# A window-attention and expert kernel: reordered tail, spare PSUM banks in the last two mixings, a separate output tile, and 24 products on constants

### Which function is being tuned?

```python
x = x + conv(ln_c(x), ...)       # roll by 3, windows of 7x7, 4 heads, roll back
t = x.reshape(B, H * W, C)
t = t + ffn(ln_t(t), ...)
# conv, per window and head:
qkv = xw @ w_qkv + b_qkv
attn = softmax((q * scale) @ k.T) + bias + mask
out = (attn @ v) @ w_proj + b_proj
# ffn, per token:
p = softmax(x @ router_w + router_b)
top_p, top_i = top_k(p, 2);  top_p = top_p / sum(top_p)
expert_out = einsum("bnd,edc->bnec", x, expert_w) + expert_b
out = sum over the two k of top_p[k] * expert_out[top_i[k]]
```

### What was edited?

The table `TAIL` gets another order: the projection and norm steps of unit 15 come ahead of most of the mixing of unit 14, and its `x2t`, `router` and `top2` steps come between that mixing's last steps. For units 14 and 15 the mixing takes turns with three banks, `ps_weight` and two quarters of `ps_win`, which attention no longer uses then; the second `y` and `x2t` of unit 15 go to a fourth. `final` writes to a new tile `xo`, from which the store reads, so that `final` waits for the store of the unit before and `residual` no longer waits for a store. Ahead of the routing transposes of unit 15, TensorE makes 24 products of constants, 128 x 512 in bf16, whose results are not used.

```diff
-TAIL = ((1, 1), (0, 3), (1, 1), (0, 1), (1, 1), (0, 2), (1, 1), (0, 1), (1, 1), (0, 5), (1, 1), (0, 6), (1, 1),
-        (0, 5), (1, 4), (0, 1), (1, 8), (2, 24))
+TAIL = ((1, 1), (0, 1), (1, 6), (0, 1), (1, 1), (0, 11), (1, 2), (0, 1), (1, 1), (0, 1), (1, 1), (0, 1), (1, 3), (0, 1), (1, 1), (0, 2), (1, 2), (0, 4), (2, 2), (1, 1), (2, 5), (1, 1), (2, 5), (1, 1), (2, 12))
...
+        xo = sb("xo", [ROWS, A, WS, C])
...
+        def weight_bank(w, fill):
+
+            spare = w.number is not None and w.number >= UNITS - 2
+            return (ps_weight, ps_win[:, 1, :], ps_win[:, 2, :])[fill % 3 if spare else 0]
+
+        def weight_free(w, fill):
+
+            return fill - 3 if w.number is not None and w.number >= UNITS - 2 else fill - 1
+
+        def token_bank(w, fill):
+
+            spare = w.number == UNITS - 1 and fill in (1, 3)
+            return ps_win[:, 3, :] if spare else ps_shared
...
-                for tile, dram in pieces(out, x2[w.par], w):
+                for tile, dram in pieces(out, xo, w):
...
-                nc.scalar.copy(x2t[:, c0:c1], ps_shared[:, 0:c1 - c0]).then_inc(token_drained, 1)
+                nc.scalar.copy(x2t[:, c0:c1], token_bank(w, 2 + i)[:, 0:c1 - c0]).then_inc(token_drained, 1)
...
             def residual(w, i):
...
-                        dve.wait_ge(out_stored, upto("out_stored", w.before(2)))
+                        dve.wait_ge(weight_drained, upto("weight_drained", w.before(2)))
...
             def final(w, i):
...
+                if i == 0 and w.has_before(1):
+                    dve.wait_ge(out_stored, upto("out_stored", w.before(1)))
...
+            def keep_awake():
+
+                for _ in range(24):
+                    mm(ps_win[:, 0, :], identb, const_bf16_tile[:, 0:512], start=True, stop=True)
...
+            def token_free(name, w, i):
+
+                if token_bank(w, (0 if name == "y" else 2) + i) is ps_shared:
+                    shared_free(name, w, i)
+                else:
+                    pe.wait_ge(probs_ready, upto("probs_ready", w))
...
             def wt_turn(w, _):
                 if w.has_before(1):
                     pe.wait_ge(weight_drained, upto("weight_drained", w.before(1)))
+                if w.number is not None and w.number >= UNITS - 2:
+                    pe.wait_ge(probs_ready, UNITS * per_unit["probs_ready"])
+                if w.number == UNITS - 1:
+                    keep_awake()
                 pe.wait_ge(top2_step, upto("top2_step", w))
...
-                    pe.wait_ge(weight_drained, upto("weight_drained", w, i))
-                    mm(ps_weight[:, 0:HALF], weight_sel[:, eh, a, :], wt[:, HALF * half:HALF * half + HALF],
+                    pe.wait_ge(weight_drained, upto("weight_drained", w, max(0, weight_free(w, 1 + i))))
+                    mm(weight_bank(w, 1 + i)[:, 0:HALF], weight_sel[:, eh, a, :], wt[:, HALF * half:HALF * half + HALF],
...
-                pe.wait_ge(weight_drained, upto("weight_drained", w, 16 + i))
-                turn_back(ps_weight, i).then_inc(weight_filled, 1)
+                pe.wait_ge(weight_drained, upto("weight_drained", w, weight_free(w, 17 + i)))
+                turn_back(weight_bank(w, 17 + i), i).then_inc(weight_filled, 1)
```

More of the change, by code:

```diff
@@ L890, in residual @@
                     if w.has_before(2):
-                        dve.wait_ge(out_stored, upto("out_stored", w.before(2)))
+                        dve.wait_ge(weight_drained, upto("weight_drained", w.before(2)))
                 nc.vector.tensor_tensor(
                     x2[w.par][:, :, k0:k1, :].rearrange("p j k c -> p k j c"),
-                    ps_shared[0:ROWS, 0:(k1 - k0) * 128].rearrange("p (k j c) -> p k j c", j=A, c=C),
+                    token_bank(w, i)[0:ROWS, 0:(k1 - k0) * 128].rearrange("p (k j c) -> p k j c", j=A, c=C),
                     x_kept[w.par][:, :, k0:k1, :].rearrange("p j k c -> p k j c"), ALU.add).then_inc(token_drained, 1)
@@ L965, in mix @@
                 tokens = x4[w.par][:, a, HALF * half:HALF * half + HALF]
-                nc.vector.tensor_tensor(tokens if eh else zt[:, a, :], ps_weight[:, 0:HALF], tokens,
+                nc.vector.tensor_tensor(tokens if eh else zt[:, a, :], weight_bank(w, 1 + i)[:, 0:HALF], tokens,
                                         ALU.mult).then_inc(weight_drained, 1)
@@ L971, in final @@
                 k0, k1 = (0, 4) if i == 0 else (4, 7)
+                if i == 0 and w.has_before(1):
+                    dve.wait_ge(out_stored, upto("out_stored", w.before(1)))
                 tokens = x2[w.par][:, :, k0:k1, :].rearrange("p j k c -> p k j c")
                 nc.vector.tensor_tensor(
-                    tokens, ps_weight[0:ROWS, 0:(k1 - k0) * 128].rearrange("p (k j c) -> p k j c", j=A, c=C),
+                    xo[:, :, k0:k1, :].rearrange("p j k c -> p k j c"), weight_bank(w, 17 + i)[0:ROWS, 0:(k1 - k0) * 128].rearrange("p (k j c) -> p k j c", j=A, c=C),
                     tokens, ALU.add).then_inc(weight_drained, 1)
@@ L1205, in y @@
             def y(w, i):
-                shared_free("y", w, i)
+                token_free("y", w, i)
+                bank = token_bank(w, i)
                 pe.wait_ge(ot_drained, upto("ot_drained", w))
                 k0, k1 = (0, 4) if i == 0 else (4, 7)
-                mm(ps_shared[0:ROWS, 0:128 * (k1 - k0)], first3[:, 0:ROWS],
+                mm(bank[0:ROWS, 0:128 * (k1 - k0)], first3[:, 0:ROWS],
                    bp.rearrange("p q c -> p (q c)")[:, 0:128 * (k1 - k0)], start=True, stop=False, skip_group_check=True)
                 for k in range(k0, k1):
-                    ins = mm(ps_shared[0:ROWS, (k % 4) * 128:(k % 4) * 128 + 128], ot[:, k, :], w_proj_rows,
+                    ins = mm(bank[0:ROWS, (k % 4) * 128:(k % 4) * 128 + 128], ot[:, k, :], w_proj_rows,
                              start=False, stop=True, skip_group_check=True)
@@ L1224, in x2t_turn @@
             def x2t_turn(w, i):
-                shared_free("x2t", w, i)
+                token_free("x2t", w, i)
                 pe.wait_ge(normed2, upto("normed2", w))
                 for k in range(*((0, 4) if i == 0 else (4, 7))):
-                    ins = nc.tensor.transpose(ps_shared[:, (k % 4) * ROWS:(k % 4) * ROWS + ROWS],
+                    ins = nc.tensor.transpose(token_bank(w, 2 + i)[:, (k % 4) * ROWS:(k % 4) * ROWS + ROWS],
                                               xc2[:, k, :, :].rearrange("p j c -> p (j c)"), ident[0:ROWS, 0:ROWS])
```

### Where does the old version spend its time?

One profiled execution on the slowest core, in us unless ns is written; L12 is line 12 of the kernel. 1 busy time (PEld: TensorE's weight loads), 2 busy tenths in 40 slices (PEclk: granted clock), 3 DMA queues, 4 the chain that ended last, 5 costly groups with the idle time before them and its releaser, 6 DMA issues.

```text
span 876.7 us, 29477 instructions
## 1 busy us (share of the span) xinstructions
PE 691.1 (79%) x12610; PEld 450.1 (51%) x12640; DVE 545.8 (62%) x1005; ACT 390.6 (45%) x705; POOL 484.6 (55%) x539
## 2 busy tenths in 40 slices
PE   0677879979897979898988989897979898876334
PEld 0355555646565555655555646655565556542201
DVE  7333656768685767666766758676766676744232
ACT  1635454636364545445563636464645555220000
POOL 4345675575757575756665474667675653520310
PEclk9969988999998999999998889999999999955555
DMA  4000221413232322213231323232321313030120
GB/s 121 19 3 3 57 57 39 88 45 76 58 76 57 66 58 58 67 38 76 55 78 39 76 57 76 57 67 59 74 57 41 76 30 76 17 79 0 43 49 18
DMA packets 19009, 47.90 MB, mean 55 GB/s; under 512 B 9536, under 2 KB 9664, under 8 KB 17344
## 3 DMA queue, kind: packets, MB, share of 16 engines
q1 hardware_dynamic: 18448, 45.06, 22.1%
q10 hardware_dynamic: 432, 0.97, 0.3%
HBM read 7.47 MB, written 6.42 MB: 16 GB/s over the span
## 4 chain that ended last, share of the span: by engine, by line
PE 53%; DVE 24%; issue 11%; ACT 5%; POOL 4%; SPq 2%; DMA 0%; DVEq 0%; ACTq 0%; POOLq 0%
DVE mx L851 8%; PE ps_acc L1273 7%; PE ps_weight L1256 7%; PE ps_win L1176 6%; PE ps_shared L1102 6%; PE ps_win L1147 5%; PE ps_pv L1191 4%; DVE zt L966 4%; PE ps_shared L1129 4%; PE ps_shared L1113 3%; PE ps_shared L1213 3%; PE ps_acc L1268 2%; PE ps_win L1170 2%; DVE x L892 2%; DVE ms L865 2%
## 5 line engine op out<-in xcount | busy, mean ns | idle before, releaser
L851 DVE TENSOR_REDUCE mx<-ps_win 128x32 f32<-128x1568 f32 x64 | 114.5, 1789 | 69.9 <-PE ps_win L1147 69.4
L966 DVE TENSOR_TENSOR zt<-ps_weight,x 128x392 f32<-128x392 f32 x128 | 71.8, 561 | 105.8 <-PE ps_weight L1256 105.3
L1256 PE MATMUL ps_weight<-wt,const_bf_tile 96*128 96x392 bf16 x256 | 95.5, 373 | 45.2 <-DVE zt L966 30.0
L761 ACT ACTIVATE pt<-ps_win 128x784 f32<-128x784 f32 x128 | 98.5, 821 | 43.7 <-PE ps_win L1176 43.2
L596 POOL TENSOR_TENSOR on<-on,obs 128x256 f32<-128x256 f32 x64 | 46.7, 729 | 118.9 <-DVE on L878 94.2
L1191 PEld LDWEIGHTS ps_pv<-vb,pt 128*49 128x49 f32 x4096 | 103.7, 127 | 14.6 <-issue 12.4
L966 DVE TENSOR_TENSOR x<-ps_weight,x 128x392 f32<-128x392 f32 x128 | 72.3, 565 | 60.2 <-PE ps_weight L1256 59.3
L1191 PE MATMUL ps_pv<-vb,pt 128*49 128x18 f32 x4096 | 108.6, 200 | 0.0
L1256 PEld LDWEIGHTS ps_weight<-wt,const_bf_tile 96*128 96x128 bf16 x256 | 25.7, 100 | 103.6 <-DVE zt L966 57.7
L751 ACT COPY mr<-ps_win 128x512 bf16<-128x512 bf16 x64 | 37.4, 585 | 92.5 <-PE ps_win L1155 92.5
L575 POOL TENSOR_TENSOR st<-st,minus_half 112x28 f32<-112x28 f32 x16 | 77.1, 4821 | 1.3
(11 more groups left out here) (129 smaller groups left out, 1315.3 us busy)
## 6 DMA issues: line engine op xcount, KB each, us to landing
x<-x SPq DMA_DIRECT2D x48, 392.0 KB, 5.1
x_kept<-xin SPq DMA_DIRECT2D x16, 392.0 KB, 3.4
x<-x2t SPq DMA_DIRECT2D x64, 98.0 KB, 2.2
xin<-x SPq DMA_DIRECT2D x32, 150.0 KB
out<-x SPq DMA_DIRECT2D x32, 150.0 KB
xin<-x SPq DMA_DIRECT2D x32, 18.0 KB
out<-x SPq DMA_DIRECT2D x32, 18.0 KB
xin<-x SPq DMA_DIRECT2D x32, 15.6 KB
```

The source lines that it names most:

```text
L761: nc.scalar.activation(pt[g % 2][:, k, :, :, :].rearrange("p a h n -> p a (h n)"), ps_win[:, :, HN * k:HN * k + HN], ACT.Exp).then_inc(pro ...
L851: nc.vector.tensor_reduce(mx[g % 2].rearrange("n a x h -> n a (x h)"), ps_win[:, :, 0:8 * N].rearrange("n a (k m) -> n a k m", m=N), AX, A ...
L966: nc.vector.tensor_tensor(tokens if eh else zt[:, a, :], ps_weight[:, 0:HALF], tokens, ALU.mult).then_inc(weight_drained, 1)
L1256: mm(ps_weight[:, 0:HALF], weight_sel[:, eh, a, :], wt[:, HALF * half:HALF * half + HALF], start=True, stop=True).then_inc(weight_filled, 1)
```

### How fast was the old version?

| quantity | value |
|---|---|
| median time | 881.97 us |
| time of the profiled execution | 878.54 us |
| span of the profiled execution | 876.7 us |
| TensorE busy | 691.1 us (79%) |
| VectorE busy | 545.8 us (62%) |
| GpSimd busy | 484.6 us (55%) |
| ScalarE busy | 390.6 us (45%) |
| mean granted TensorE clock | 0.895 of full speed |

### Faster or slower?

Change in run time: -4.6%.

The kernel with the change takes 845.08 us, median of 4 runs (838.31 to 855.94), against 885.2 us for the kernel before (878.93 to 894.95; its three runs and one more beside the change). The ratio is 0.9544, 95% interval 0.9428 to 0.966: faster. It leaves out one slow run of each kernel, 855.94 and 894.95 us. The profiled execution took 843.03 us, its span is 841.2 us, 35.5 us shorter than the 876.7 us of before.

The account below looks back on a forecast made before the run. No engine is full in the tail; unit 15's chain from norm to routing transposes and the last mixing set its end. 19 - 6 + 11 + 2 = 26 us off the 876.7 us span gives near 851, time 853 us, range 845 to 864.

Parts of the forecast that it names:

- two chains: Tail: unit 15's own norm, router, top two and routing transposes; then the last mixing, with VectorE waiting 0.60 us sixteen times.
- the first term: Unit 15's norm chain: the reorder brings 21 us, mixing steps between router and top two give back about 2: 19 us earlier.
- The products, minus 6 us,: Ahead of unit 15's routing transposes: 24 products start near 820, take 7 to 10 us, end 5 to 8 us after top two.
- The last mixing and the final transposes, plus 13 us,: End of tail: three banks and full clock shorten the last mixing by 11 us; final transposes in two banks give 2.
- The premise of a full clock: Last mixing: at full clock VectorE sets the pace, plus 11 us; at half clock TensorE would, about 16 us, plus 6.
- the forecast 10 us for these steps: Last mixing: with three banks and a full clock VectorE sets the pace, 16 times 0.62 us.
- The way to a slower time: Steady part: output tile holds last additions until the previous store lands, over 2 us in 14 units, about 886 us; slower 0.01.

### Why was the prediction right in some parts and too small in its sum?

The main cause of the result is the three PSUM banks of the mixing, in both of the last units. (In a mixing TensorE fills a bank and VectorE multiplies out of it, 16 times.) With the banks alone, in the old order, the kernel took 0.9671 of the time before and its tail, counted from the routing transposes of unit 14 to the end, fell from 92.8 to 64.5 us. The new order alone gave 0.9892 and a tail of 77.5 us. Both without the products gave 0.9587 and 53.9 us, and the 24 products then put 4.4 us back (58.3 us in the kernel as changed). With one bank a mixing step took 0.57 us on VectorE and 0.60 us of waiting for TensorE to refill the bank; with three the steps start 0.48 us apart where nothing else holds them. The fourth bank is in these numbers too; by an estimate from the traces it gives about 2 us of them in the new order, and none in the last stretch, where it is not used: with it the second projection starts 1.09 us after the first instead of 2.04, and the second half of the turned tokens 0.41 us after the first instead of 1.57. The clock rose together with the banks, and what it gave on top of them is not separated; with one bank and a clock raised by filler products the tail lost only 7.9 us. By the Trainium skill, page "PSUM — Partial Sum Buffer", section "Summary: rules for kernel authors", PSUM is to be read, while a matmul runs, from a different bank than the one it writes, or at least a different quadrant. The kernels' own waits keep to that: in the kernel before, VectorE's one-bank step at 846.24 us began 0.04 us after the record of the product that filled the bank (0.51 us from 845.69) had ended.

- **That no engine is full and two chains set the end** was right. VectorE's busy time in the tail went from 29.2 to 27.0 us while the tail lost 34.5 us.
- **The step that failed is the first term, "the top two would be ready 19 us earlier".** The prediction took it as the work of the order alone: token sum 10 us earlier, square sum 4 instead of 15.1 us behind it, 2 us given back. It used the three banks only for the last mixing and left out that unit 14's mixing has them too, and that most of this mixing stands ahead of unit 15's turned tokens in TensorE's order. Measured from the first transposes to GpSimd's last routing step, the top two came 26.1 us earlier (57.5 to 31.4 us). With the order alone the second transposes came 16.0 us earlier: the token sum 13.0 us and the square sum's gap 10.7 us, but 5.2 us were lost again as the finished norm waited behind one-bank mixing steps, and about 2.6 us on the way from there to the routing transposes. The banks, in unit 14's mixing above all, are the 10.1 us on top (41.62 to 31.52 us from the first transposes to the second).
- **The products, minus 6 us,** were sized well: they ended 5.3 us after the top two and moved the transposes out by 5.15 us. Part of this was luck: their start was put near 820 us and came at 812.5, the top two near 822 and came at 814.3, and the two errors cancel. The 0.43 us a product is also what the trace shows at half clock, but it doesn't follow from the row it was drawn from: 1.19 us for three products of 392 columns, scaled to 512, is 0.52. The worth of the products was not sized well: the prediction gave a full clock in the last mixing 11 us against 6 us at half clock, and without the products the rest took 22.4 instead of 21.65 us, so they gave back 0.75 us. With 48 products the transposes moved out by 5.9 us more, for 1.4 us.
- **The last mixing and the final transposes, plus 13 us,** came out at 13.5 us (35.17 to 21.65). The premise of a full clock was only half right: the mean granted clock there was 0.82, and 0.73 without the products, where the gain was still 12.8 us. Nor did VectorE set the pace throughout: its 16 steps took 10.7 us, of which it worked 7.9, and the longest wait for TensorE was 1.90 us, behind expert products at the lower clock. That the forecast 10 us for these steps came so close is in part luck, since a step where nothing holds it takes 0.48 and not 0.62 us. Most of this gain came from the banks: one bank and filler products, with mean clocks of 0.70 and 0.71, took only 2.2 us off this stretch.
- **The way to a slower time, the single output tile holding every unit back,** did not show. The attention part ahead of the tail took 782.9 us against 783.9 us before.
- **The sum.** Predicted from span to span: 26 us. Measured: 35.5. Of the difference, 8 us lie between the two routing transposes: the banks there gave 10.1 us that the sum did not have, the order alone 16.0 of its 19 us, and the products cost 5.15 instead of 6. The last stretch gave 0.5 us more than forecast and the part ahead of the tail 1.0. The forecast time was 853 us, 845 to 864; the median of 845.08 us lies at its lower edge, and the ratio, applied to the 881.97 us of before, gives 842 us, below it. The medians lie 40 us apart, more than the spans; the interval of the ratio, 0.9428 to 0.966, takes in the 0.96 of the spans.

### What carries over to other kernels?

Where two engines take turns on one buffer, count the pitch of a turn, work plus wait, against the work alone, and look at every place where that loop stands in an engine's order: each user of the extra buffers gains, not only the last one. A step moved ahead in the order is worth its full price only if what stands ahead of it on the other engines is short too; here the order without the banks left a finished norm waiting 5.3 us. Warming-up work in a wait should end before the wait does: 24 products in a wait that ended about 1.8 us after their start cost 5.15 us and returned 0.75.

### What did the runs show of the hardware that was not expected?

- VectorE's mixing step has a record of 0.56 to 0.57 us, but where its input stands ready the next one starts 0.47 to 0.48 us after it (822.29 and 822.77 us in the kernel after). A pitch read from durations alone is too long by 0.09 us.
- The clock that the products raised did not last. In the kernel after, the products of 512 columns began 0.43 us apart; the last 14 weight loads for them began at 816.31 us and the load behind them at 819.34, 0.22 us each, and the mixing began at the full clock (granted 1.00 from 819.55 to 823.08 us, with TensorE busy for 2.03 of these 3.53 us). Yet from 823.08 us the three bias products took 1.14 us again, the half level of 1.2 GHz (0.66 us at the full 2.4 GHz); the granted clock was 0.51 until 826.20 us, in which TensorE was busy all the time, and 0.98 from 826.25 us to the last expert product's end. By the Trainium skill, page "TensorE: Matmul & The Clock Gate", section "Wait — 56ns, not 53.3ns?", products of 512 columns start 426.7 ns apart at the half clock and 215.7 ns at the full one; the trace agrees, with 0.43 and 0.22 us.
- The part ahead of the tail, with the same instructions but for the output tile, took 778.4 to 787.5 us in the six traces other than that of the banks in the old order, which took 792.3 us. The spread is nearly as much as the order is worth on top of the banks (10.5 us), and it is why the tail was counted from a mark of its own.
